# A mixture of low-rank experts moved from between a memory's serial rounds to behind them

### Which function is being tuned?

```python
# layer 1, memory: 2048 tokens, width 128, D = 32, CHUNK = 64
for c0 in range(0, S, CHUNK):
    g = _grad_fn(W_state, k[:, sl], v[:, sl]) * GRAD_SCALE      # per token
    g = g * jnp.minimum(MAX_GRAD_NORM / norm(g), 1.0)
    (S_state, W_state), Wtraj = jax.lax.scan(step, (S_state, W_state), xs)
    h = jax.nn.silu(einsum('bto over W1 of each token', q[:, sl], W1t))
    outs.append(jnp.einsum('bto,btpo->btp', h, W2t))
out = retrieved @ Wo.T
out = out * jax.lax.rsqrt(jnp.mean(out * out, -1, keepdims=True) + EPS) * norm_g
return out * (hidden @ gW.T + gb)

# layer 1, feed-forward: 128 -> 512 -> 128, E = 3 experts of rank 8
def _mole(x, W, b, A, Bm, Rw):
    gates = jax.nn.softmax(einsum('bsd,de->bse', x, Rw), axis=-1)
    base = einsum('bsd,dh->bsh', x, W) + b
    zg = einsum('bsd,edr->ebsr', x, A) * gates
    return base + SCALING * einsum('ebsr,erh->bsh', zg, Bm)
h = jax.nn.relu(_mole(x, W1, b1, A1, B1, R1))
return _mole(h, W2, b2, A2, B2, R2)
```

### What does the change do?

The experts leave the rounds. The gate's four products (`gates`), which stood behind the rounds, move ahead of the first round and into rounds 0 and 1, and ACT keeps them in `tt_G`. Behind the rounds the experts run by pairs of chunks (`q` = 0, 1): a hidden step makes the products of both chunks into two banks, ACT does the relu of the first chunk and DVE that of the second. The four products of `second` write four groups of 32 partitions of one bank; the routing (`route`, `back`, `turn`, `exps`) is done once for a pair. The memory's own closing work is woven between the hidden steps, and ACT's table of Ln and Exp is loaded once, ahead. The hidden activations of all four chunks have room of their own, in what the rounds have left free.

```diff
-        mo_h = [tt_a, tt_gate]
-        MO_AHEAD = 3
+        mo_h = tt_rp.rearrange("p a b -> p (a b)")[:, 0:4 * T].rearrange("p (c m f) -> p c m f", c=NCH, m=4)
+        tt_G = tt_X
...
+            def gates(c):
+                nc.tensor.matmul(PS[:, 4 + c], tt_gw, ck(xn, c), start=True, stop=True).then_inc(S("tt_og"), 1)
+
+            pe.wait_ge(S("tt_ends"), 1)
+            gates(2)
+            gates(3)
+
+            def hidden(q, m):
+                u = 4 * q + m
+                b = 4 + 2 * (u % 2)
+                if u < 2:
+                    pe.wait_ge(S("tt_gate"), NCH)
+                else:
                     pe.wait_ge(S("mo_relu"), u - 1)
+                    pe.wait_ge(S("mo_relud"), u - 1)
+                for i in range(2):
+                    nc.tensor.matmul(PS[:, b + i], mo_w1[:, m], ck(xn, 2 * q + i), start=True, stop=False, skip_group_check=True)
+                for i in range(2):
+                    o = 64 * i
+                    nc.tensor.matmul(PS[:, b + i], mo_bm1[o:o + 32, m], mo_zT0[o:o + 32, q], start=False, stop=True, skip_group_check=True).then_inc(S("mo_hid"), 1)
...
+                for m in range(4):
+                    nc.tensor.matmul(PS[32 * m:32 * m + 32, c % 2], mo_ar2[:, m], mo_h[:, c, m], start=True, stop=True).then_inc(S("mo_zm"), 1)
...
-            pe.wait_ge(S("tt_ends"), 1)
-            for m in range(MO_AHEAD):
-                hidden(0, m)
...
-                experts(n)
+                if n == 0:
+                    pe.wait_ge(S("mo_zT"), NCH)
+                if n < 2:
+                    gates(n)
                 pe.wait_ge(S("tt_u"), n + 1)
...
             tt_rounds(pe, grad, ret)
+            hidden(0, 0)
+            ret(NM - 1, 1, NM // 2 - 1, 1)
+            hidden(0, 1)
+            ret(NM - 1, 1, NM // 2 - 1, 2)
+            hidden(0, 2)
             pe.wait_ge(S("tt_ret"), NM)
             for c in range(NCH):
                 nc.tensor.matmul(PS[:, c], tt_woT[lo], ck(tt_ret, c)[lo], start=True, stop=True).then_inc(S("tt_o"), 1)
+            hidden(0, 3)
             for c in range(NCH):
                 pe.wait_ge(S("tt_osq"), c + 1)
                 pe.wait_ge(S("tt_okept"), c + 1)
                 nc.tensor.matmul(PS[:, c], avg, ck(tt_osq, c), start=True, stop=True).then_inc(S("tt_oms"), 1)
+            hidden(1, 0)
+            second(0)
+            second(1)
+            hidden(1, 1)
+            back(0)
+            base(0, 2)
+            hidden(1, 2)
+            base(1, 3)
+            turn(0)
+            hidden(1, 3)
+            mend(0, 2)
+            mend(1, 3)
+            second(2)
+            second(3)
+            base(2, 4)
+            back(1)
+            base(3, 5)
+            turn(1)
+            mend(2, 4)
+            mend(3, 5)
...
+            def relu(q, m):
+                u = 4 * q + m
+                act.wait_ge(S("mo_hid"), 2 * u + 1)
+                nc.scalar.activation(mo_h[:, 2 * q, m], PS[:, 4 + 2 * (u % 2)], ACT.Relu, bias=mo_b1[:, m:m + 1]).then_inc(S("mo_relu"), 1)
...
+            nc.scalar.preload_act_table_set(LN_EXP_SET)
...
+            def relu(q, m):
+                u = 4 * q + m
+                dve.wait_ge(S("mo_hid"), 2 * u + 2)
+                nc.vector.tensor_scalar(mo_h[:, 2 * q + 1, m], PS[:, 5 + 2 * (u % 2)], mo_b1[:, m:m + 1], 0.0, ALU.add, ALU.max).then_inc(S("mo_relud"), 1)
```

More of the change, by code:

```diff
@@ L2083, in program @@
         mo_g0, mo_st0 = arena.f32_3(NB, EX), arena.f32_3(2, NB)
-        mo_g, mo_st = arena.f32_3(4, EX), arena.f32_3(2, 4)
-        mo_zg = arena.f32_3(4, 32)
+        mo_g, mo_st = arena.f32_3(8, EX), arena.f32_3(2, 8)
+        mo_zg = arena.f32_3(8, 32)
         mo_zg0 = tt_ret[:, 0:NB * 32].rearrange("p (t f) -> p t f", f=32)
         mo_zT0 = tt_th[:, 0:2 * CH].rearrange("p (a b) -> p a b", b=CH)
-        mo_zp, mo_zT = tt_th[:, 2 * CH:3 * CH], tt_th[:, 3 * CH:4 * CH]
-        mo_h = [tt_a, tt_gate]
-        MO_AHEAD = 3
+        spare = tt_gp.rearrange("p a b -> p (a b)")
+        mo_zp, mo_zT = spare[:, 0:2 * CH].rearrange("p (a b) -> p a b", a=2), spare[:, 2 * CH:3 * CH]
+        tt_osq, tt_ors = spare[:, 3 * CH:7 * CH], spare[:, 7 * CH:11 * CH]
+        mo_h = tt_rp.rearrange("p a b -> p (a b)")[:, 0:4 * T].rearrange("p (c m f) -> p c m f", c=NCH, m=4)
+        tt_G = tt_X
         G_kt, G_k, G_v, G_k2, G_ec, G_s = 0, 32, 96, 192, 193, 196
@@ L2168, in tt_pe @@
             pe.wait_ge(S("mo_w_in"), 16 * 7)
[L2170 to L2174, removed]
-                    pe.wait_ge(S("mo_relu"), u - 1)
-                o = 64 * (c % 2)
-                nc.tensor.matmul(PS[:, 6 + u % 2], mo_w1[:, m], ck(xn, c), start=True, stop=False)
-                nc.tensor.matmul(PS[:, 6 + u % 2], mo_bm1[o:o + 32, m], mo_zT0[o:o + 32, c // 2], start=False, stop=True).then_inc(S("mo_hid"), 1)
@@ L2180, in second @@
[L2180 to L2201, removed]
@@ L2203, in mend @@
-            def mend(c):
-                pe.wait_ge(S("mo_zT"), NCH + c + 1)
[L2205 to L2224, removed]
@@ new lines, in second, with back @@
+            def second(c):
+                pe.wait_ge(S("mo_relud" if c % 2 else "mo_relu"), 4 * (c // 2) + 4)
+                if c < 2:
+                    pe.wait_ge(S("tt_oln"), NCH)
+                else:
+                    pe.wait_ge(S("mo_zg"), 2)
+                    pe.wait_ge(S("mo_zT"), NCH + 2)
+                for m in range(4):
+                    nc.tensor.matmul(PS[32 * m:32 * m + 32, c % 2], mo_ar2[:, m], mo_h[:, c, m], start=True, stop=True).then_inc(S("mo_zm"), 1)
+            def back(q):
+                pe.wait_ge(S("mo_zp"), 2 * q + 2)
+                for i in range(8):
+                    t = nc.tensor.matmul(PS[:, 0, i * 32:(i + 1) * 32], mo_zp[:, i // 4, i % 4 * P:(i % 4 + 1) * P], mo_stack, start=True, stop=True)
+                t.then_inc(S("mo_z"), 1)
@@ new lines, in turn, with base @@
+            def turn(q):
+                pe.wait_ge(S("mo_zg"), q + 2)
+                for i in range(8):
+                    o = 64 * (i // 4)
+                    t = nc.tensor.matmul(PS[o:o + 32, 1, i % 4 * P:(i % 4 + 1) * P], mo_zg[:, i], ident, start=True, stop=True)
+                    if i % 4 == 3:
+                        t.then_inc(S("mo_tz"), 1)
+            def base(c, bank):
+                for m in range(4):
+                    t = nc.tensor.matmul(PS[:, bank], mo_w2[:, m], mo_h[:, c, m], start=(m == 0), stop=False, skip_group_check=True)
@@ L2230, in grad, with mend @@
+            def mend(c, bank):
+                o = 64 * (c % 2)
+                pe.wait_ge(S("mo_zT"), NCH + c + 1)
+                nc.tensor.matmul(PS[:, bank], mo_bm2[o:o + 32], mo_zT[o:o + 32], start=False, stop=True, skip_group_check=True).then_inc(S("mo_out"), 1)
             def grad(n, p, pair, ret):
@@ L2276, in tt_pe @@
             tt_rounds(pe, grad, ret)
-            for j in (1, 2):
-                ret(NM - 1, 1, NM // 2 - 1, j)
-            experts(NM)
+            pe.wait_ge(S("mo_w_in"), 16 * 7)
+            hidden(0, 0)
[3 more added lines that the diff above has]
+            hidden(0, 2)
             pe.wait_ge(S("tt_ret"), NM)
@@ L2352, in tt_act, with gates @@
             act.wait_ge(S("mo_w_in"), 16 * 7)
[L2354 to L2359, removed]
+            def gates(c):
+                act.wait_ge(S("tt_packed"), 1)
+                act.wait_ge(S("tt_og"), c + 1)
+                k = (c + 2) % NCH
+                nc.scalar.activation(ck(tt_G, k), PS[:, 4 + k], ACT.Identity, bias=v("gb")).then_inc(S("tt_gate"), 1)
@@ L2361, in keep @@
+            def relu(q, m):
+                u = 4 * q + m
+                act.wait_ge(S("mo_hid"), 2 * u + 1)
+                nc.scalar.activation(mo_h[:, 2 * q, m], PS[:, 4 + 2 * (u % 2)], ACT.Relu, bias=mo_b1[:, m:m + 1]).then_inc(S("mo_relu"), 1)
             def keep(c):
                 act.wait_ge(S("mo_zm"), 4 * c + 4)
[L2363 to L2368, removed]
+                if c >= 2:
+                    act.wait_ge(S("mo_z"), 2)
+                nc.scalar.activation(mo_zp[:, c % 2], PS[:, c % 2], ACT.Copy).then_inc(S("mo_zp"), 1)
@@ L2369, in exps @@
+            def exps(q):
+                act.wait_ge(S("mo_sub"), q + 2)
                 nc.scalar.activation(mo_g, mo_g, ACT.Exp).then_inc(S("mo_exp"), 1)
             def turned(c):
+                o = slice(64 * (c % 2), 64 * (c % 2) + 32)
                 act.wait_ge(S("mo_tz"), NCH + c + 1)
[L2373 to L2386, removed]
@@ L2388, in tt_act, with outs @@
-            for m in range(MO_AHEAD - 1):
-                relu(0, m)
+                if c >= 2:
+                    act.wait_ge(S("mo_out"), c - 1)
+                nc.scalar.activation(mo_zT[o], PS[o, 1], ACT.Copy).then_inc(S("mo_zT"), 1)
+            def outs(c):
+                act.wait_ge(S("tt_o"), c + 1)
+                nc.scalar.activation(ck(tt_osq, c), PS[:, c], ACT.Square).then_inc(S("tt_osq"), 1)
```

(96 more changed lines are left out.)

### What does the profiler show before the change?

One profiled execution on the slowest core, in us unless ns is written; L12 is line 12 of the kernel. 1 busy time (PEld: TensorE's weight loads), 2 busy tenths in 40 slices (PEclk: granted clock), 3 DMA queues, 4 the chain that ended last, 5 costly groups with the idle time before them and its releaser, 6 DMA issues.

```text
span 4211.8 us, 122537 instructions
## 1 busy us (share of the span) xinstructions
PE 3789.4 (90%) x50694; PEld 2064.9 (49%) x50694; DVE 3080.0 (73%) x5238; ACT 2566.7 (61%) x3806; POOL 1258.9 (30%) x1089
## 2 busy tenths in 40 slices
PE   6799999999999999978997999999998699999998
PEld 2365555555555555645443555555554233333333
DVE  7788988888989888935335666666666677777772
ACT  6456666666667666644225565555554376767775
POOL 0566666666666666611000000000002011111121
PEclk8899999999999999986557999999999799999999
DMA  2123223222222232210100000000001301011100
GB/s 71 36 62 79 72 63 84 73 63 79 72 74 72 62 82 75 62 41 11 31 17 5 4 4 3 4 5 4 4 7 32 99 18 23 19 22 20 25 2 11
DMA packets 85533, 167.57 MB, mean 40 GB/s; under 512 B 23352, under 2 KB 37352, under 8 KB 83712
## 3 DMA queue, kind: packets, MB, share of 16 engines
q1 hardware_dynamic: 84737, 158.81, 14.5%
q10 hardware_dynamic: 223, 0.61, 0.1%
HBM read 40.89 MB, written 8.52 MB: 12 GB/s over the span
## 4 chain that ended last, share of the span: by engine, by line
PE 40%; issue 23%; POOL 18%; DVE 11%; ACT 7%; DMA 0%; POOLq 0%; SPq 0%; DVEq 0%; ACTq 0%
POOL arena L1428 9%; POOL arena L1432 7%; PE banks L1768 6%; PE banks L2892 5%; PE banks L1731 3%; ACT arena L3037 2%; PE banks L1749 2%; DVE arena L1938 2%; PE banks L2850 2%; PE banks L2866 2%; PE banks L1787 2%; POOL arena L1412 1%; DVE arena L1957 1%; ACT arena L1868 1%; DVE arena L1311 1%
## 5 line engine op out<-in xcount | busy, mean ns | idle before, releaser
L3120 DVE TENSOR_REDUCE arena<-banks 128x2 f32<-128x1024 f32 x512 | 613.8, 1222 | 198.4 <-PE banks L2857 94.1
L3037 ACT ACTIVATE arena<-banks 128x1024 f32<-128x1024 f32 x512 | 521.2, 1024 | 217.3 <-PE banks L2873 104.5
L1428 POOL TENSOR_TENSOR arena<-arena 128x512 f32<-128x512 f32 x384 | 424.5, 1127 | 635.0 <-DVE arena L1311 627.5
L1432 POOL TENSOR_TENSOR arena<-arena 128x1024 f32<-128x1024 f32 x192 | 533.0, 2776 | 15.1
L1938 DVE CUSTOM_DVE_ANT_0 arena<-arena,banks 128x512 f32<-128x512 f32 (+3 forms) x640 | 361.6, 602 | 144.8 <-issue 139.6
L960 PE MATMUL banks<-arena 128*128 128x512 f32 x768 | 369.9, 626 | 27.8 <-issue 15.2
L1876 ACT ACTIVATE arena<-banks 128x512 f32<-128x512 f32 (+3 forms) x320 | 168.8, 527 | 338.2 <-PE banks L1750 337.0
L2892 PE MATMUL banks<-arena 128*32 128x256 f32 x4096 | 334.3, 393 | 15.7 <-issue 10.2
L1868 ACT ACTIVATE arena<-arena 128x128 f32<-128x128 f32 (+15 forms) x256 | 328.7, 1285 | 14.3 <-DVE arena L1950 9.9
L1731 PE MATMUL banks<-arena 64*128 64x512 f32 (+3 forms) x1280 | 320.7, 577 | 7.0 <-issue 4.9
L1290 DVE TENSOR_REDUCE arena<-arena 128x16 f32<-128x1024 f32 x192 | 229.9, 1215 | 107.2 <-ACT arena L1150 107.0
(11 more groups left out here) (464 smaller groups left out, 7816.5 us busy)
## 6 DMA issues: line engine op xcount, KB each, us to landing
arena<-arena SPq DMA_DIRECT2D x768, 64.0 KB
arena<-arena SPq DMA_DIRECT2D x96, 384.0 KB, 3.6
arena<-arena SPq DMA_DIRECT2D x96, 128.0 KB, 3.4
arena<-in_lf_wqkv SPq DMA_DIRECT2D x6, 1024.0 KB, 5.2
arena<-arena SPq DMA_DIRECT2D x8, 512.0 KB
arena<-features_k SPq DMA_DIRECT2D x30, 128.0 KB
arena<-features_q SPq DMA_DIRECT2D x15, 216.0 KB
arena<-in_lf_wqkv SPq DMA_DIRECT2D x6, 512.0 KB, 3.9
```

Of the source, the lines that this page charges most:

```text
L1428: nc.gpsimd.tensor_tensor(r[:, :, e * H2:(e + 1) * H2], q[:, j, :, (1 - e) * H2:(2 - e) * H2], s[:, j, 1, e * H2:(e + 1) * H2].unsqueeze(1 ...
L1432: nc.gpsimd.tensor_tensor(a, a, lf_rb, ALU.add).then_inc(S("lf_rot" + x), 1)
L3037: nc.scalar.activation(bi_PT[n % 4], PS[:, 2 * bi_slot("S", n):2 * bi_slot("S", n) + 2].rearrange("p a b -> p (a b)"), ACT.Exp).then_inc(S ...
L3120: nc.vector.tensor_reduce(bi_max[j % 2][:, t, :, c], PS[:, 2 * slot:2 * slot + 2], AX.X, ALU.max).then_inc(S("bi_mx"), 1)
```

### What were the times without the change?

| what | us |
|---|---|
| time, median of 3 runs (lowest, highest) | 4208.85 (4200.62, 4209.78) |
| the profiled execution's own time | 4214.16 |
| its span | 4211.8 |
| TensorE matmul busy in the span | 3789.4 |
| DVE busy | 3080.0 |
| ACT busy | 2566.7 |
| POOL busy | 1258.9 |
| the stretch of the rounds, 1945 to 2235: TensorE busy | 266.07 |
| the same stretch: DVE busy, ACT busy | 115.86, 76.13 |

### What happened to the run time?

The kernel now needs 1.1% less time.

The changed kernel took 4159.16 us, median of four runs (4148.65 to 4169.16), against 4204.74 us for the kernel before (4198.84 to 4209.78): a ratio of 0.9892, 95% interval 0.9862 to 0.9921, or about 46 us less. The forecast was 4171 us with a range of 4157 to 4198: the measured median is 12 us under it, near the lower end. Some 4 of these 12 us are the starting point, since the forecast set out from 4208.85 us, the median of the kernel before on record, and that kernel took 4204.74 us beside the changed one; the other 8 are the change's own.

A forecast was written before the change was run, and what follows sets the result against it. One serial chain of 32 rounds was taken to set the time. 79 us won in the rounds less 40 us given back behind them made 39 us less, 4170 us; predicted 4171 us, 4157 to 4198 in 8 of 10 cases.

The forecast's parts named there:

- The rounds: 31 clip intervals, 279.2 us at 9.0 us each, fall to 6.45 us each, 200 us in all: 79 us less.
- the gate's products: Gate's products placed in rounds 0 and 1 give back about 2 us.
- The start: Ahead of the rounds: starting without three hidden slices ahead gains about 2 us.
- The clock in the rounds: TensorE's clock in the rounds, 0.53 before, was not expected to rise.
- The stretch behind the rounds: Behind the last round: about 128 slots plus turns, 75 us against 35 us before, giving back 40 us.
- The clock behind the rounds: Behind the rounds: first 13 us taken at half speed, adding 7 us.
- The way to the other side: Clock stays low behind the rounds, perhaps through relu and routing waits: 134 us, 4229 us; slower had chance 0.05.
- Who shares the work: Behind the rounds: ACT and DVE have about half as much to do and share the relus; no separate size.

### Why was the prediction right, and where its size was off?

The main cause of the measured gain: 29 of 32 serial rounds had each carried a slice of independent TensorE work in a wait of 0.91 us, at about half clock. The slice mostly held TensorE for 1.9 to 3.9 us, and for up to 5.4 with a routing step in it; what was longer than the wait stood on the chain. A round of the kernel before shows it, and so does the wait in a round of the changed kernel (timelines, PE):

```profile
2047.04 3.78 PE L2201 MATMUL banks<-arena 128*128 128x512 f32 x4
2050.75 0.42 PE L2249 MATMUL banks<-arena 64*32 64x64 f32 x2
```

```profile
2146.77 0.42 PE L2248 MATMUL banks<-arena 64*32 64x64 f32 x2 [0.91 <-DVE arena L2608]
```

This slice delays the product behind it by 3.71 us less 0.91, that is 2.8 us, and its round took 9.19 us from clip to clip where a round without a slice takes 6.45. Without the slices the rounds take 201.7 us instead of 279.2, and the same work behind them costs 32.3 us more, because there it runs packed and mostly at full clock. That the rounds' part comes from moving the slices and from nothing else is shown by the kernel before with only that done: its rounds take 200.7 us. Layer 1 fell from 389.5 to 343.0 us, the time by about 46 us (ratio 0.9892, 0.9862 to 0.9921).

- The rounds. Forecast: each returns to the 6.45 us that the last three rounds, which had no slice, already showed, 79 us less, and 2 us back for the gate's products. Measured: 77.5 us less, with 6.45 us between nearly all clips. Right to half a microsecond; reading the price from rounds of the same kernel without the work was the safe step.
- The start. Forecast: 2 us won, since no hidden steps run ahead. Measured: 1.3 us. But in eight other runs that stretch is back at 72.5 to 72.9 us and in four it is 70.9 to 71.4, against 72.2 before, and the kernel with 48 fulfilled waits added far behind it went from 70.9 to 72.9; this term is not shown to exist.
- The clock in the rounds. Forecast: it stays low. Measured: 0.50, right.
- The stretch behind the rounds. Forecast: 75 us from the last round's last product to the next layer, 40 more than before. Measured: 67.4, and 32.3 more than before. This is the term that was mis-sized, by 8 us. It counted 128 instruction slots of 512 columns one behind the other, at 0.45 us each. The pairing puts the mends of two chunks, which use different 32 rows of the array, next to each other, and then they run side by side: four instructions take 1.13 us where four in a row take 1.8. The 32 mend instructions of the hidden steps were busy for 9.6 us instead of 14.4 (32 x 0.45), and the last mends gain the same way: some 6 of the 8 us.

```profile
L2191 PE MATMUL banks<-arena 32*128 32x512 f32 x32 | 9.6, 681 | 0.0
```

  With the hidden steps' mends issued apart and over all 128 rows, so that these did not run side by side, the stretch was 2.2 us longer in spite of a better mean clock (0.94 against 0.89). The Trainium skill says on its page "TensorE: Matmul & The Clock Gate", section "Why this matters for your kernels", that products over few rows gain by running at the same time in distinct row groups; the trace agrees, at 1.13 against 1.8 us for two mends.
- The clock behind the rounds. Forecast: 7 us lost to 13 us at half speed at the start. Measured: a mean clock of 0.89 over 67.4 us, that is 15 us at half speed and 7.4 us lost. The size is right by luck, for the picture is not: the clock rose after 4 us and then fell twice, though TensorE had no gap. With Wo's product made over 128 rows instead of 32 the falls were gone and the stretch was 5.0 us shorter.
- The way to the other side. Forecast: the clock stays low behind the rounds, held there by waits for relus and routing, 4229 us. It did not, and there were no such waits. But the danger was real by another road: with each mend issued behind its own product, the same instructions in another order, the clock stayed at 0.50 for 40 us of unbroken work, layer 1 took 368.7 us and the kernel 4182.62 us, half of the gain gone. Over 128 rows in that very order it rose within 5 us, and layer 1 took 347.0 us. So no wait held it. What released it was filling the rows, which also took away the changes between 128 and 32 rows, and these two are not told apart there. For the rows speaks Wo's product, where filling them left the number of changes as it was. When work over few rows brings the clock down and when not stays open: with the slices only moved, the same product over 32 rows left it full.
- Who shares the work. The relus' split between ACT and DVE was expected to keep them off the path. It is not needed: with all relus on ACT the stretch behind the rounds took 70.6 us against 70.4.

The forecast did not price what the order behind the rounds is worth. With the slices only moved, unpaired and unwoven, layer 1 took 366.2 us and the kernel 4183.91 us: moving is 23 us of layer 1's gain and the rest of the change the other 23. Of these, 12.6 are one pause: TensorE stood idle for 14.3 us at the end of layer 1 while ACT changed its table between each root's Ln and Exp, and for 1.70 us in the changed kernel. Leaving out only the preload of ACT's table of Ln and Exp cost 9.9 us of it, as TensorE waited 6.51 us for the roots and came back at the low clock.

Of the 52.8 us between the two profiled spans, 5.2 lie ahead of layer 1 and 1.1 behind it, in code that is the same; they are not the change's.

### What carries over to other kernels?

A serial chain has room for other work only up to the length of its wait; price a filler as its length minus that wait, at the clock of that stretch, and compare with its price in a packed stretch behind. When such work is collected, put products over few rows next to one another in different row groups, and if they must stand alone, consider filling them up to all rows with zeros: at the full clock eight such instructions took 3.71 us over 128 rows and 3.70 over 32, and in the two places where it was tried here the clock came up or stayed up. Compare versions by the stretch that the edit touches, since the untouched layer behind took 995.6 to 1008.6 us, as the program around it was changed.

### What did the runs show of the hardware?

- TensorE's clock does not follow the profile's busy time alone. Alternating products over 128 and over 32 rows kept it at 1.2 GHz for 40 us at 100% busy; the same sequence over 128 rows got 2.4 GHz within 5 us. Once it is up, the alternation does not bring it down at once: in the run with the slices only moved, pairs over 128 and 32 rows went on at about 1.05 us each. The Trainium skill, page "TensorE: Matmul & The Clock Gate", section "Why this matters for your kernels", advises to keep TensorE busy without pause to get the full clock; here that was not enough, and the measurement decides.
- A change between 128 and 32 rows costs time even at the full clock. The steps with mends apart, over 32 rows and then over 128 rows (timelines of the two runs, PE):

```profile
2203.04 1.12 PE L2188 MATMUL banks<-xn,arena 128*128 128x512 f32 x2
2204.10 1.12 PE L2190 MATMUL banks<-arena 32*128 32x512 f32 x2
2205.15 1.12 PE L2188 MATMUL banks<-xn,arena 128*128 128x512 f32 x2
```

```profile
2184.52 1.02 PE L2194 MATMUL banks<-arena 128*128 128x512 f32 x2
2185.38 1.02 PE L2192 MATMUL banks<-xn,arena 128*128 128x512 f32 x2
2186.24 1.02 PE L2194 MATMUL banks<-arena 128*128 128x512 f32 x2
```

  From start to start of a pair of instructions it is 1.05 us with the change of rows and 0.86 without, 0.19 us for each change. The Trainium skill's page "TensorEngine Tiling (Array Packing)", section "Key Properties", says that a change of tiling mode drains TensorE; the trace agrees, with 0.19 us lost at each change.
- A change of ACT's table costs about 1.34 us, 1.28 of them the load itself: from Ln to Ln it was 3.94 us with two loads between and 1.26 without.
- 48 instructions without work shifted the length of an untouched layer of 1000 us by 3 us, up in one program and down in another, where repetitions agreed within 0.2 us.
